# Unread bf16 matmuls in five stages of a decoder kernel, and identity matmuls in place of fp32 transposes

### What does this kernel compute?

```python
def _layernorm(x, axis=-1, eps=1e-05):
    m = jnp.mean(x, axis=axis, keepdims=True)
    v = jnp.var(x, axis=axis, keepdims=True)
    return (x - m) / jnp.sqrt(v + eps)

x = _layernorm(x + _L0_attn_ref(x, ...))          # causal attention, rope
x = _layernorm(x + _L0_xattn_ref(x, ctx_1024, ...))  # quaternion product in the Fourier domain
x = _layernorm(x + _L0_ffn_ref(x, ...))           # 8 small experts
x = _layernorm(x + _L1_attn_ref(x, ...))          # gated scan
x = _layernorm(x + _L1_xattn_ref(x, ctx_1024, mask_BxS2_ik0, ...))
x = _layernorm(x + _L1_ffn_ref(x, ...))           # bitnet: quantized, conv, silu, quantized
x = _layernorm(x + _L2_attn_ref(x, ...))          # rwkv recurrence
x = _layernorm(x + _L2_xattn_ref(x, ctx_1024, ctx_1024, ...))  # sigmoid attention
x = _layernorm(x + _L2_ffn_ref(x, ...))           # fp4: block-quantized gate, up, down
x = _layernorm(x + _L3_attn_ref(x, ...))          # causal attention
x = _layernorm(x + _L3_xattn_ref(x, ctx_1024, ctx_1024, ...))
x = _layernorm(x + _L3_ffn_ref(x, ...))           # 4 rounds of 16 routed experts
```

### Which lines change?

A helper issues `count` bf16 matmuls of 512 columns (identity times a constant mask) into a PSUM bank whose content is not needed at that moment; nothing reads the result. Calls of it are put into rwkv (ten trains of three for each chunk), fp4 (three ahead of each of four tiles and each of four `back` pieces), sigmoid attention (two ahead of seven of eight `weigh` units) and bitnet (three ahead of two of the four hidden blocks). For four chunks that makes 120 + 96 + 56 + 24 = 296 matmuls. And every fp32 `transpose` of the passes, except those of the probabilities in softmax attention, becomes an ordinary fp32 matmul with the identity as its moving operand: 416 instructions in 108 groups, 44 of them in the norms.

```diff
@@ new helper @@
+def keep_warm(nc, P, bank, count):
+
+
+    for _ in range(count):
+        nc.tensor.matmul(bank, P.ident_bf[:], P.causal8[:], start=True, stop=True)
@@ Norm.tensor; the same edit in Attention.turn_att, SigmoidAttention, Quaternion, SmallExperts, GatedScan, Bitnet, Fp4 @@
         for t in range(TILES):
             pe.wait_ge(S["n_normed"], self.at("n_normed", t + 1))
-            mm = nc.tensor.transpose(st.ps[:, 3, t * 128:(t + 1) * 128], self.x_tok[:, t], self.P.col("ident"))
+            mm = nc.tensor.matmul(st.ps[:, 3, t * 128:(t + 1) * 128], self.x_tok[:, t], self.P.col("ident"), start=True, stop=True)
         mm.then_inc(S["n_turned"], 1)
@@ SigmoidAttention.tensor @@
         def weigh(n):
             t, a = n // 2, n % 2
+            if n:
+                keep_warm(nc, P, ps[:, V], 2)
             pe.wait_ge(S["expd"], self.at("expd", n + 1))
@@ Bitnet.tensor @@
             if j >= 2:
+                keep_warm(nc, P, ps[:, 3], 3)
                 pe.wait_ge(S["conved"], self.at("conved", j - 1))
...
             for j in range(4):
-                mm = nc.tensor.transpose(ps[:, t % 2, 128 * j:128 * j + 128], conv[:, j, t * 128:(t + 1) * 128],
-                                         P.col("ident"))
+                mm = nc.tensor.matmul(ps[:, t % 2, 128 * j:128 * j + 128], conv[:, j, t * 128:(t + 1) * 128],
+                                         P.col("ident"), start=True, stop=True)
             mm.then_inc(S["wide"], 1)
@@ Rwkv.tensor @@
+        for k in range(10):
+            yield self.start + 2.6 + 2.0 * k
+            if k == 0:
+                pe.wait_ge(S["x_out"], self.at("x_out", 0))
+            keep_warm(nc, P, ps[:, 3], 3)
         yield self.start + 23.0
@@ Fp4.tensor @@
         for t in range(TILES):
             yield self.tile_at(t)
             if t == 0:
                 pe.wait_ge(S["turned_out"], self.at("turned_out", 1))
                 pe.wait_ge(P.ready["fp4"], 4)
+            keep_warm(nc, P, ps[:, 3], 3)
             if t >= 1:
                 pe.wait_ge(S["silued"], self.at("silued", t))
...
         def back(t):
+            keep_warm(nc, P, ps[:, 3], 3)
             pe.wait_ge(S["quant_out"], self.at("quant_out", t // 2 + 1))
...
             for j in range(self.NI):
                 w = min(128, I2 - 128 * j)
-                mm = nc.tensor.transpose(ps[0:w, 0, 128 * j:128 * j + 128], hq[:, t, 128 * j:128 * j + w],
-                                         P.col("ident"))
+                mm = nc.tensor.matmul(ps[0:w, 0, 128 * j:128 * j + 128], hq[:, t, 128 * j:128 * j + w],
+                                         P.col("ident"), start=True, stop=True)
             mm.then_inc(S["att_turned"], 1)
```

More of the change, by code:

```diff
@@ L531, in turn_att @@
             for t in range(TILES):
-                mm = nc.tensor.transpose(ps[:, T, t * 128:(t + 1) * 128], att[:, t], P.col("ident"))
+                mm = nc.tensor.matmul(ps[:, T, t * 128:(t + 1) * 128], att[:, t], P.col("ident"), start=True, stop=True)
             mm.then_inc(S["att_turned"], 1)
@@ L775, in tensor @@
         for t in range(TILES):
-            mm = nc.tensor.transpose(ps[:, 0, t * 128:(t + 1) * 128], att[:, t], P.col("ident"))
+            mm = nc.tensor.matmul(ps[:, 0, t * 128:(t + 1) * 128], att[:, t], P.col("ident"), start=True, stop=True)
         mm.then_inc(S["att_turned"], 1)
@@ L865, in tensor @@
         for t in range(TILES):
-            mm = nc.tensor.transpose(ps[:, 2, t * 128:(t + 1) * 128], self.ctx_feat[:, t * 128:(t + 1) * 128],
-                                     P.col("ident"))
+            mm = nc.tensor.matmul(ps[:, 2, t * 128:(t + 1) * 128], self.ctx_feat[:, t * 128:(t + 1) * 128],
+                                     P.col("ident"), start=True, stop=True)
         mm.then_inc(S["ctx_turned"], 1)
@@ L1011, in tensor @@
         for t in range(TILES):
-            mm = nc.tensor.transpose(ps[0:NE8, 3, t * 128:(t + 1) * 128], eq[:, 2, t], P.col("ident"))
+            mm = nc.tensor.matmul(ps[0:NE8, 3, t * 128:(t + 1) * 128], eq[:, 2, t], P.col("ident"), start=True, stop=True)
         mm.then_inc(S["turned"], 1)
@@ L1104, in tensor @@
         for t in range(TILES):
-            mm = nc.tensor.transpose(ps[:, 2, t * 128:(t + 1) * 128], state[:, t * 128:(t + 1) * 128], P.col("ident"))
+            mm = nc.tensor.matmul(ps[:, 2, t * 128:(t + 1) * 128], state[:, t * 128:(t + 1) * 128], P.col("ident"), start=True, stop=True)
         mm.then_inc(S["turned"], 1)
@@ L1157, in tensor @@
         for t in range(TILES):
-            mm = nc.tensor.transpose(ps[:, 0, t * 128:(t + 1) * 128], xq[:, t], P.col("ident"))
+            mm = nc.tensor.matmul(ps[:, 0, t * 128:(t + 1) * 128], xq[:, t], P.col("ident"), start=True, stop=True)
         mm.then_inc(S["turned"], 1)
@@ L1431, in tensor @@
         for t in range(TILES):
-            mm = nc.tensor.transpose(ps[:, 3, t * 128:(t + 1) * 128], xq[:, t * 128:(t + 1) * 128], P.col("ident"))
+            mm = nc.tensor.matmul(ps[:, 3, t * 128:(t + 1) * 128], xq[:, t * 128:(t + 1) * 128], P.col("ident"), start=True, stop=True)
         mm.then_inc(S["turned"], 1)
```

### What does the profiler show before the change?

The page is one execution under the profiler, slowest core; times in us unless marked ns, Lnnn a source line. Parts: engine busy times, 40 slices in busy tenths (PEclk is TensorE's granted clock), DMA queues, the critical chain, the costliest instruction groups (busy, mean ns, idle before and its releaser), DMA issues. The chain is left out here.

```text
span 1554.9 us, 26012 instructions
## 1 busy us (share of the span) xinstructions
PE 1174.9 (76%) x9438; PEld 862.6 (55%) x9501; DVE 831.2 (53%) x2415; ACT 645.1 (41%) x1189; POOL 231.0 (15%) x394
## 2 busy tenths in 40 slices
PE   4878597756587888778688655776879696969693
PEld 2545454434364555545454434454558696969693
DVE  5753647682636554364557684546543344445423
ACT  3232155245324544322155334333533374747472
POOL 1000000000000001100100000000010163545443
PEclk7587689666659987877598765669988697989896
DMA  9992000000000000000000000000000464637372
GB/s 349 379 387 89 1 1 1 1 0 1 1 1 1 1 1 8 8 1 1 1 1 1 1 1 1 1 0 1 1 8 1 142 165 130 183 116 201 105 219 73
DMA packets 67436, 100.49 MB, mean 65 GB/s; under 512 B 8747, under 2 KB 30763, under 8 KB 66926
## 3 DMA queue, kind: packets, MB, share of 16 engines
q1 hardware_dynamic: 59662, 87.96, 18.0%
q0 software_dynamic: 4480, 9.30, 1.7%
q10 hardware_dynamic: 3168, 1.57, 0.3%
HBM read 54.38 MB, written 44.41 MB: 64 GB/s over the span
## 5 line engine op out<-in xcount | busy, mean ns | idle before, releaser
L384 POOL TENSOR_SCALAR var<-moments 128x4 f32<-128x4 f32 x44 | 11.2, 255 | 1079.1 <-DVE moments L372 1079.1
L594 DVE TENSOR_REDUCE arena<-ps 128x8 f32<-128x512 f32 x128 | 87.6, 684 | 119.0 <-PE ps L492 118.0
L665 ACT ACTIVATE arena<-arena 128x512 f32<-128x512 f32 x128 | 80.5, 630 | 156.9 <-DVE arena L597 156.4
L1901 PE MATMUL ps<-e_w,e_h_t 128*128 128x144 f32 (+1 forms) x992 | 140.3, 285 | 0.1
L1885 PE MATMUL ps<-e_x_t,e_w 128*128 128x128 f32 x992 | 139.6, 287 | 0.1
L1885 PEld LDWEIGHTS ps<-e_x_t,e_w 128*128 128x128 f32 x992 | 129.9, 203 | 0.6 <-DVE e_x_t L2141 0.4
L1901 PEld LDWEIGHTS ps<-e_w,e_h_t 128*128 128x128 f32 x992 | 126.1, 190 | 0.3 <-issue 0.2
L2141 DVE COPY e_x_t<-ps 128x128 f32<-128x128 f32 x124 | 36.1, 292 | 162.2 <-PE ps L1877 161.2
L524 PE MATMUL ps<-v_pairs,arena 128*64 128x18 f32 x2048 | 91.6, 226 | 29.0 <-DVE arena L608 25.4
L1959 ACT ACTIVATE e_h_t<-ps 128x512 f32<-128x512 f32 x124 | 74.1, 598 | 93.8 <-PE ps L1885 93.7
L524 PEld LDWEIGHTS ps<-v_pairs,arena 128*64 128x64 f32 x2048 | 79.8, 154 | 54.1 <-issue 49.8
(11 more groups left out here) (433 smaller groups left out, 2296.3 us busy)
## 6 DMA issues: line engine op xcount, KB each, us to landing
rows<-zero SPq DMA_DIRECT2D x128, 260.0 KB, 7.8
e_w<-in_w SPq DMA_DIRECT2D x124, 256.0 KB, 3.0
e_x<-rows SPq DMA_DIRECT2D x124, 65.0 KB, 3.2
w_exp<-in_w SPq DMA_DIRECT2D x1, 4096.0 KB, 19.6
rows<-e_y,e_place POOLq DMA_INDIRECT x93, 3.4
w_exp<-in_cols SPq DMA_DIRECT2D x1, 1328.0 KB, 13.2
w_exp<-in_cols SPq DMA_DIRECT2D x1, 1152.0 KB, 9.7
xt_all<-in_xt SPq DMA_DIRECT2D x4, 256.0 KB
```

Source lines behind the costliest of these rows:

```text
L594: own.after(nc.vector.tensor_reduce(mx[:, n % 2], sc, AX.X, ALU.max))
L665: nc.scalar.activation(prob[:, n % 2], prob[:, n % 2], ACT.Exp, scale=scale).then_inc(S["expd"], 1)
L1901: mm = nc.tensor.matmul(ps[:, Y + s % 2, first:NE + D], self.h_t[:, s % 3, 128 * j:128 * j + 128], self.w2[:, s % 4, j, first:], start=(j ...
```

### What were the times without the change?

| what | us |
|---|---|
| time, median of 3 runs | 1560.05 (1558.51 to 1563.51) |
| the profiled execution's own time | 1556.66 |
| its span | 1554.9 |
| TensorE matmul busy | 1174.9 (76%) |
| VectorE busy | 831.2 (53%) |
| ScalarE busy | 645.1 (41%) |
| GpSimd busy | 231.0 (15%) |
| mean granted TensorE clock | 0.782 |

### What was predicted before the run?

The prediction took the passes to be bound by two streams' chains of short steps, and by a full TensorE where both use it. Its sum was 1,560 - 70 + 30 + 15 = 1,535 us, between 1,490 and 1,580 us.

### Faster or slower?

Change in run time: +1.4%.

The kernel after takes 1582.85 us (median of 10 executions, 1575.44 to 1585.38), the kernel before 1560.67 us beside it (10 executions, 1550.75 to 1570.99). The ratio is 1.0138 with a 95% interval of 1.0111 to 1.0166: the change makes the kernel slower by 22 us (17 to 26), although TensorE is granted a higher clock, 0.838 on average in the profiled execution where it was 0.782. The profiled execution of after took 1582.99 us, with a span of 1581.2 us.

The account below looks back on a forecast made before the run.

Parts of the forecast that it names:

- What the clock saves: In the passes, a further fifth at full clock halves about 168 us of TensorE's work, some 80 us; 70 us taken.
- What bounds the kernel: In the passes, two streams chain short steps between TensorE and ScalarE or VectorE; where both use TensorE it is full.
- That small matmuls and transposes don't raise the clock: Fp4 beside sigmoid attention: TensorE busy without a gap for 8 us, still at half clock; added wide bf16 matmuls should raise it.
- The trains' own time: The 296 unread matmuls, at 0.3 us each, add some 90 us of TensorE's time, mostly in gaps; 15 us show.
- The longer groups: Each of 108 transpose groups grows by 0.5 to 1.0 us, about 70 us in all; 30 us show.
- The strongest way to the other side: Clock mostly stays, trains too thin between the other stream's pieces; added time remains, near 1,585 us; chance of slower 0.24.
- TensorE's busy time in the passes: In the first 30 slices, about 1,165 us, TensorE was taken as busy about 0.72 of the time, some 840 us.

### Why was the prediction wrong?

The prediction had 1,535 us and a chance of 0.24 for slower; measured were 1582.85 us, 22 us slower than before. The main cause is the second half of the change, the identity matmuls in place of transposes: with them alone the kernel took 1582.05 us (ratio 1.0142, 1.0066 to 1.0217), as much as with the whole change; with the unread matmuls alone, and the transposes back, 1565.69 us (ratio 1.0036, 1.0000 to 1.0072). An identity matmul counts as two TensorE records where a transpose counts as one, so each of 108 groups on the two streams' chains gets longer, a norm's group of four 1.16 us instead of 0.60 at full clock and 2.08 instead of 1.24 us at half clock.

- What the clock saves, 70 us: this is the step that failed. It assumed that a further fifth of the passes would run at full clock. By the windows of the profiled executions the mean clock from 0 to 1190 us rose from 0.76 to 0.81 with the trains alone and to 0.82 with the whole change; as the clock is either half or full, that is about a tenth of the time. And less of that was worth anything: with the trains alone TensorE's busy time without them is 1236.4 - 93.1 = 1143.3 us against 1174.9, 32 us less and not 80, and the time went up by 7 us instead of down by 55 (the 70 less the 15 of the trains).
- What bounds the kernel: the prediction said that chains of short steps bound the passes, and that nearly all of TensorE's time is on them or in a full TensorE. The first part holds. The second doesn't where many of the trains were put: beside rwkv, sigmoid attention waits about 3 us a turn for ScalarE, which loads a table of 1.28 us at each change between sigmoid and exponential. Such a turn took 11.05 us before and 11.04 us with the whole change.
- That small matmuls and transposes don't raise the clock, and wide bf16 matmuls are needed for it: the runs speak against it. With each transpose issued two and three times, and no unread matmul, the mean clock of the executions, 0.77 to 0.79 before, was 0.80 to 0.81 and 0.83 to 0.84. And in the stretch that the prediction took this from, fp4 beside sigmoid attention, the same small matmuls without a train among them ran partly at full clock in an execution of the kernel with the unread matmuls in rwkv alone, 45 us at 0.84 instead of 53 us at 0.63.
- The trains' own time, 90 us, 15 of them visible: with the trains alone the 296 matmuls took 93.1 us. The size came out, though not for the reason given, a shorter matmul at a higher clock: the mean of one stayed at 435 ns (446 for the like ones before), and the sum is 0.31 us for each because they overlap. Their share in the end can't be told from the clock's gain, only the sum of both: a ratio of 1.0036. In four stretches that hold most of the trains of one pair of chunks, 215 us became 222. The one with sigmoid attention beside rwkv took 61 us instead of 55. With the whole change it did too, and there the 6 us lie in one part of it, where TensorE had hardly a gap before: 10.7 us became 17.3, with unread matmuls for 7.3 us of them in the fixed order ahead of pieces that the chain waited for.
- The longer groups: the prediction had 70 us more of TensorE's time and 30 us of it in the end. The groups' busy time grew from 100.5 to 162.5 us, 62 us, and the kernel with only this change was 22 us slower, with its mean clock up from 0.78 to 0.80. This term was nearly right as a net price; what the length alone costs is less sure, as follows.
- The strongest way to the other side was put at 1,585 us, with the clock staying where it is. The time came out so, but not for that reason: the clock rose and the time rose too. That the number fits is luck.
- A small slip: TensorE's busy time in the passes was taken as 840 us; the windows give 887 us up to 1190 us. It changes the terms by some 5%.

Whether it is the length alone: with each transpose issued twice instead and nothing else changed, the kernel took 1563.84 us (ratio 1.0050, 1.0003 to 1.0098), with each issued three times 1579.19 us (1.0108, 1.0073 to 1.0144), so length without a change of kind costs some 8 us a time. With the unread matmuls kept, doubled transposes took 1579.45 us (1.0118) against 1582.85 (1.0138) with identity matmuls, no clear difference. But without the unread matmuls the equally long identity matmuls took 1582.05 us, by the ratios 14 us more than doubled transposes, with intervals that just overlap; the difference sits in stretches where the clock was lower with the identity matmuls. In the stretch of small experts beside quaternion the clock was 0.80 to 0.84 in all six passes through it of the three kernels with repeated transposes, and 0.73 to 0.76 in those of the kernels with identity matmuls everywhere or outside the norms. But it was 0.70 to 0.74 in the kernel before, too. Whether the kind of instruction keeps the clock down there, or only the moment at which each piece falls, stays open. So the length of the groups accounts for a third of the 22 us or somewhat more, 8 us of 22, and 13 us in the pair that keeps the unread matmuls; the rest is not explained. It also stays open why the identity matmuls outside the norms cost 25 us (1588.06 us, ratio 1.0160, 1.0121 to 1.0198), no less than all of them together, while those in the norms alone gave a ratio of 1.0033 (0.9973 to 1.0093).

### What carries over to other kernels?

A higher mean clock is not a gain in itself: here it went from 0.78 to 0.84 while the time rose by 22 us, since the clock came with longer groups on the chains and more work in TensorE's fixed order. Before filling TensorE in a stretch, look at what its idle time waits for. Where it was ScalarE's tables, unread matmuls cost nothing and a faster TensorE gained nothing (11.05 and 11.04 us a turn); where TensorE had no gaps, they added their own length (10.7 to 17.3 us). Test the two halves of such a change apart, and, as the clock scatters single results by 10 us and more, add a dose (once, twice, three times) to a pair before a cause is named. Go by more than one profiled execution when a stretch is compared: the last attention here differs by 8 us between executions whatever the change.

### What did the runs show of the hardware?

A fp32 transpose runs at full clock among other work: a norm's group of four takes 0.60 us where the granted clock is full, and 1.24 us at half clock. The Trainium skill says in "TensorE: Matmul & The Clock Gate", "Part 4: PE-mode transpose", that the full clock does not engage for transpose-mode instructions. The runs here don't bear that out for fp32 transposes among other work: with each issued once, twice and three times the mean clock of the executions was 0.77 to 0.79, 0.80 to 0.81 and 0.83 to 0.84, and the identity matmuls in their place, equally long as two, gave 0.80. Which of the matmuls beside them raised it is not told apart.

The time of one and the same program moves with the granted clock. The kernel with identity matmuls in the norms alone took 1550 to 1552 us in six of ten executions, at a mean clock of 0.795 to 0.801, and 1570 to 1573 us in the other four, at 0.787 to 0.789. The last attention of the passes shows it in one stage: of the eleven profiled executions six have it at 45 to 47 us, at 0.81 to 0.85, and five at 53 or 54 us, at 0.67 or 0.68. With identity matmuls alone it was short, and with the trains alone, which have no train in it, long:

```profile
1176.00:1221.00 45.00, 38.67 (x386) 0.85 0.02 7
```

```profile
1161.00:1215.00 54.00, 48.86 (x392) 0.67 0.02 6
```

A fp32 transpose of 128 by 128 has one TensorE record and a fp32 matmul of that size two. Doubled transposes at full clock start 0.11 us apart (from 529.88 to 530.71 us are eight of them), and a group of four goes from 0.60 to 1.16 us with identity matmuls, so here the transpose is the cheaper form by nearly a factor of two.
